# Last expert's rows in a table of their own, the other rows read back and added beforehand, and one batch fewer of products on GpSimd

### What does this kernel compute?

```python
def reference(...):
    x = L0_attn_x                                   # (8, 512, 128)
    xn = _layernorm(x, axis=-1)
    s = _L0_attn_ref(xn, ...)                       # per token: (16 x 8) q, k, v; att = softmax(q k^T) (16 x 16); att v; Wout
    g = _silu(_L0_ffn_ref(xn, ...))
    return x + s * g

# in _L0_ffn_ref, h1 = hidden + projected attention, x = layernorm(h1):
    top_p, top_i = jax.lax.top_k(softmax(x @ router_weight), 2)
    top_p = top_p / jnp.sum(top_p, axis=-1, keepdims=True)
    cap = int(np.ceil(N * K / E * 1.25))            # 1280 rows an expert
    ...                                             # each expert's rows gathered, padded to cap
    fc1 = jax.nn.gelu(jnp.einsum('ech,ehf->ecf', xt, moe_w1))
    fc2 = jnp.einsum('ecf,efh->ech', fc1, moe_w2).reshape(T, H)
    moe_out = jnp.zeros((N, H)).at[padded_tid].add(fc2 * padded_probs[:, None])
    return h1 + moe_out
```

### What does the change do?

The last expert's results are scattered to a new table `last_rows` with one row a token, set to zero beforehand; its row indices are halved on GpSimd. The table of all other experts is read back into `prod` and `qkv_h` once their scatters have landed, and added to h1 (`row_base`, `tail_base`); after the last expert the new table is read, 256 KB a batch, and added (`row_last`, `tail_sum`). The sums are dealt out otherwise: TensorE has one batch, GpSimd three, VectorE four. The second products of batch 7 are made by VectorE, not by GpSimd. In the first round of the attention, `pairs(1, 0)` goes ahead of `differences(0)`, behind a wait for TensorE's sum of the first half of batch 0. ScalarE is given an unread silu before the gates.

```diff
@@ -56,7 +56,7 @@
 OWN_VALUES = 6
 
 KEYS_AMID = ((3,), (4,), (5, 6, 7))
-POOL_SCORES = {5: 0, 6: 2, 7: 4}
+POOL_SCORES = {5: 0, 6: 2}
 BANKS = 3
 
 ORDER = [i // 2 + i % 2 * (E // 2) for i in range(E)]
@@ -68,19 +68,20 @@
 FIRST_EMPTY = 3
 
 EXPONENTIAL_AFTER = {1: 4, 3: 5, 5: 6, 6: 7}
-COPY_AFTER = {0: 6, 2: 7}
+COPY_AFTER = {0: 6}
 TURN_AT = {1: 3, 3: 4, 4: 5}
 OUT_AFTER = {0: 2, 2: 3, 4: 4, 6: 5}
 SUMS_AFTER = {1: 3, 3: 4, 4: 5}
 V_AFTER = {0: 4, 2: 5, 4: 6, 6: 7}
 Q_AFTER = {0: 6, 2: 7}
 
-TAIL_BANKS = 4
-
-PE_ROWS, POOL_ROWS, DVE_ROWS = (0, 1, 2, 3), (5, 6), (4, 7)
-READ_ORDER = (4, 5, 0, 7, 6, 1, 2, 3)
-SILU_ORDER = (4, 0, 5, 7, 1, 6, 2, 3)
-POOL_GATES, DVE_GATES = (5, 0), (4, 1, 2, 3)
+PE_ROWS, POOL_ROWS, DVE_ROWS = (2,), (5, 6, 3), (4, 0, 1, 7)
+BASE_ORDER = (4, 5, 0, 6, 1, 3, 7, 2)
+READ_ORDER = (4, 5, 0, 1, 6, 2, 3, 7)
+SILU_ORDER = (4, 5, 0, 1, 6, 2, 3, 7)
+POOL_GATES, DVE_GATES = (5, 3), (4, 0, 1, 2)
+
+ZEROS = S + S // TOPK
 
 LAST_OUT = (4, 5)
 
@@ -92,6 +93,8 @@
     slots_d = nc.dram_tensor("slot_rows", (SLOTS + S * T * TOPK, ROW), F32, kind="Internal").ap()
 
     expert_d = nc.dram_tensor("expert_rows", (SLOTS + TOPK * CAP + FIRST_EMPTY, D), F32, kind="Internal").ap()
+
+    last_d = nc.dram_tensor("last_rows", ((SLOTS + TOPK * CAP + FIRST_EMPTY + 1) // TOPK, D), F32, kind="Internal").ap()
 
     with ExitStack() as ctx:
         def sb(name, shape, dt=F32):
@@ -174,9 +177,14 @@
         w1_sb = room(flat, 2 * CT * ROW + 5 * CAP, 2, FF)
         w2_sb = room(flat, 2 * CT * ROW + 5 * CAP + 2 * FF, 2, FH, D)
         inner = room(flat, 2 * CT * ROW + 4 * CAP, 2, T)
-        yg = room(flat, 0, S, TT, TOPK, D)
+        yb = room(flat, 0, S, TT, D)
         share = sb("share", [P, 2, T])
 
+
+        def rows_before(s):
+
+            return room(prod if s < S // 2 else qkv_h[:, 0].rearrange("p s c -> p (s c)"),
+                        s % (S // 2) * TT * TOPK * D + (4 * H * H * HD if s < S // 2 else 0), TT, TOPK, D)
 
         def score_pair(s, p):
 
@@ -242,6 +250,7 @@
         gate = sb("gate", [P, TOPK, NT])
         ebase1 = sb("ebase1", [P, E])
         gate_e, to_e, to_at = sb("gate_e", [P, 3, CT]), sb("to_e", [P, 3, CT]), sb("to_at", [P, 3, CT], U32)
+        odd_e = sb("odd_e", [P, CT])
         tot16 = sb("tot16", [P, NT * E], BF16)
         mask16 = sb("mask16", [P, NT, E], BF16)
         scatter_at = sb("scatter_at", [P, TOPK, NT], U32)
@@ -258,12 +267,12 @@
             proj_ready h1_done proj_read spread2_done dev2_done off2_done z2_done row_of_logits
             route diff_done route_exp mask_done tot_ready tot_kept pos_ready index_done empty_clear empty_made zero_out zero_rows scattered
             q_ready q_read k_ready k_kept v_ready v_read q_copied pool_made pool_read outer_ready outer_kept qk_summed rows_turned rows_kept own row_diff row_exp pv_made pv_summed sum_known share_wide sums_turned share_kept ao_done attn_ready attn_done
-            part_ready part_kept told gate_known to_known
-            tail_in tail_sum row_sum pool_row silu_done gate_done res_done pool_gate pool_res""".split()
+            part_ready part_kept told halved gate_known to_known
+            tail_in tail_sum row_sum row_done pool_row pool_done silu_done gate_done res_done pool_gate pool_res""".split()
         W = {n: sem(n) for n in names}
         x_in = [sem(f"x_in{i}") for i in range(TT)]
         w_in, ye_out, y_out = ([sem(f"{n}{i}") for i in range(2)] for n in ("w_in", "ye_out", "y_out"))
-        moe_in = [sem(f"moe_in{i}") for i in range(S)]
+        moe_in, last_in = ([sem(f"{n}{i}") for i in range(S)] for n in ("moe_in", "last_in"))
         xe_in = [sem(f"xe_in{i}") for i in range(2 * 3)]
         block = ctx.enter_context(nc.Block())
 
@@ -358,6 +367,9 @@
                                  empty[:, par, a:a + 1, :].broadcast_to([P, E // 2, ROW])).then_inc(W["zero_out"], 16)
             for s in range(S):
                 sp.dma_start(expert_d[1 + s * E * P:1 + (s + 1) * E * P, :].rearrange("(p a) d -> p a d", p=P),
+                             empty[:, 0, 0:1, 2:2 + D].broadcast_to([P, E, D])).then_inc(W["zero_rows"], 16)
+            for s in range(S // TOPK):
+                sp.dma_start(last_d[s * E * P:(s + 1) * E * P, :].rearrange("(p a) d -> p a d", p=P),
                              empty[:, 0, 0:1, 2:2 + D].broadcast_to([P, E, D])).then_inc(W["zero_rows"], 16)
 
 
@@ -385,11 +397,15 @@
                 sp.wait_ge(W["part_ready"], PARTS * (e + 1))
                 load_weights(e + 2)
 
+            sp.wait_ge(W["row_diff"], S)
             for par in range(2):
-                sp.wait_ge(ye_out[par], 16 * CT * (E // 2))
+                sp.wait_ge(ye_out[par], 16 * CT * (E // 2 - par))
+            for s in BASE_ORDER:
+                sp.dma_start(rows_before(s).rearrange("p a k d -> p a (k d)"),
+                             expert_d[1 + s * T * TOPK:1 + (s + 1) * T * TOPK, :].rearrange("(a p k) d -> p a (k d)", p=P, k=TOPK)).then_inc(moe_in[s], 16)
+            sp.wait_ge(ye_out[1], 16 * CT * (E // 2))
             for s in READ_ORDER:
-                sp.dma_start(yg[:, s].rearrange("p a k d -> p a (k d)"),
-                             expert_d[1 + s * T * TOPK:1 + (s + 1) * T * TOPK, :].rearrange("(a p k) d -> p a (k d)", p=P, k=TOPK)).then_inc(moe_in[s], 16)
+                sp.dma_start(yb[:, s], last_d[s * T:(s + 1) * T, :].rearrange("(a p) d -> p a d", p=P)).then_inc(last_in[s], 16)
 
             def store(s):
                 sp.dma_start(out[s].rearrange("(a p) d -> p a d", p=P), xr[:, s]).then_inc(y_out[s % 2], 16)
@@ -730,13 +746,19 @@
                 dve.wait_ge(W["share_kept"], summed(S - 1) + 1)
                 V.tensor_tensor(k_all[:, S - 1, at], head_bank(S - 1, p)[:, at], share[:, (S - 1) % 2, at], ALU.mult).then_inc(W["ao_done"], 1)
 
-            def row_sum(s):
+            def row_base(s):
 
                 dve.wait_ge(moe_in[s], 16)
-                n = 2 * DVE_ROWS.index(s)
-                V.tensor_tensor(yg[:, s, :, 0, :], yg[:, s, :, 0, :], yg[:, s, :, 1, :], ALU.add).then_inc(W["row_sum"], 1)
+                n, y = 2 * DVE_ROWS.index(s), rows_before(s)
+                V.tensor_tensor(y[:, :, 0, :], y[:, :, 0, :], y[:, :, 1, :], ALU.add).then_inc(W["row_sum"], 1)
                 dve.wait_ge(W["row_sum"], n + 1)
-                V.tensor_tensor(yg[:, s, :, 0, :], yg[:, s, :, 0, :], xn_all[:, :, s, :], ALU.add).then_inc(W["row_sum"], 1)
+                V.tensor_tensor(y[:, :, 0, :], y[:, :, 0, :], xn_all[:, :, s, :], ALU.add).then_inc(W["row_sum"], 1)
+
+            def row_last(s):
+
+                dve.wait_ge(last_in[s], 16)
+                dve.wait_ge(W["row_sum"], 2 * DVE_ROWS.index(s) + 2)
+                V.tensor_tensor(yb[:, s], yb[:, s], rows_before(s)[:, :, 0, :], ALU.add).then_inc(W["row_done"], 1)
 
             def residual_of(s, at, attention, nth):
 
@@ -760,14 +782,18 @@
                 residual_of(S - 1, slice(2 * p * D, 2 * (p + 1) * D), bank[LAST_OUT[p]][:, 0:2 * D], len(DVE_GATES) + 2 + p)
 
             dve.wait_ge(W["zero_out"], 16 * 2 * CT)
-            dve.wait_ge(W["zero_rows"], 16 * S)
+            dve.wait_ge(W["zero_rows"], 16 * ZEROS)
             pairs(0, 0)
             pairs(0, 1)
             for s in range(S):
+                if s == 0:
+                    dve.wait_ge(W["outer_ready"], 1)
+                    pairs(1, 0)
                 if s < S - 1:
                     differences(s)
                 if s + 1 < S:
-                    pairs(s + 1, 0)
+                    if s:
+                        pairs(s + 1, 0)
                     pairs(s + 1, 1)
                 if 0 < s < S // 2:
                     normalize(s - 1)
@@ -780,11 +806,15 @@
                 (own_values if s == OWN_VALUES else values)(s, 1)
                 if s == OWN_VALUES:
                     own_sums(s)
+            for s in DVE_ROWS:
+                row_base(s)
             for p in range(2):
                 normalize_last(p)
-            row_sum(DVE_ROWS[0])
+            for s in DVE_ROWS[:2]:
+                row_last(s)
             gated(DVE_GATES[0])
-            row_sum(DVE_ROWS[1])
+            for s in DVE_ROWS[2:]:
+                row_last(s)
             for s in DVE_GATES[1:]:
                 gated(s)
             gated_late()
@@ -1063,12 +1093,16 @@
 
                 M.matmul(bank[PE_ROWS.index(s)].rearrange("p (a d) -> p a d", a=TT), C["identf"][:], xn_all[:, :, s, :], start=True, stop=False)
 
-            def tail_sum(s):
+            def tail_base(s):
 
                 pe.wait_ge(moe_in[s], 16)
                 for k in range(TOPK):
-                    i = M.matmul(bank[PE_ROWS.index(s)].rearrange("p (a d) -> p a d", a=TT), C["identf"][:], yg[:, s, :, k, :], start=False, stop=(k == TOPK - 1))
-                i.then_inc(W["tail_sum"], 1)
+                    M.matmul(bank[PE_ROWS.index(s)].rearrange("p (a d) -> p a d", a=TT), C["identf"][:], rows_before(s)[:, :, k, :], start=False, stop=False)
+
```

(43 more changed lines are left out.)

### What did one profiled run look like?

How to read it: one execution, slowest core, us unless ns; L and a number is a source line. 1 busy time by engine, 2 the same in 40 slices (tenths; PEclk the granted TensorE clock), 3 DMA queues, 4 the chain that set the end, 5 groups by cost and what they waited for, 6 DMA issues and landing times.

```text
span 382.8 us, 5577 instructions
## 1 busy us (share of the span) xinstructions
PE 296.4 (77%) x1926; PEld 249.5 (65%) x1926; DVE 336.8 (88%) x484; ACT 178.7 (47%) x396; POOL 253.2 (66%) x276
## 2 busy tenths in 40 slices
PE   0657549457944758798997999999999997999791
PEld 0546439456943758797976787967968875667430
DVE  5968999999998769999999999999999958994247
ACT  3647474754561051502114457476755267951130
POOL 2099986695201777777773678688779877777270
PEclk9965858696986697999999999999999999999867
DMA  7499992000000111111114934232432041111776
GB/s 181 108 207 226 259 296 74 0 2 0 3 0 0 50 57 50 56 53 54 56 51 122 291 90 119 77 98 56 141 95 75 27 141 48 48 57 48 251 224 194
DMA packets 53722, 38.13 MB, mean 100 GB/s; under 512 B 5497, under 2 KB 50366, under 8 KB 53694
## 3 DMA queue, kind: packets, MB, share of 16 engines
q1 hardware_dynamic: 49086, 28.25, 28.8%
q0 software_dynamic: 4608, 9.51, 7.3%
HBM read 16.55 MB, written 21.20 MB: 99 GB/s over the span
## 4 chain that ended last, share of the span: by engine, by line
DVE 33%; POOL 26%; PE 15%; issue 13%; SPq 5%; DMA 3%; ACT 3%; DVEq 0%; POOLq 0%; ACTq 0%
POOL expert_rows L1470 15%; POOL prod L1408 7%; DVE prod L333 5%; DVE prod L322 4%; DVE score L502 4%; PE banks L1033 4%; POOL qkv_h L325 4%; DVE qkv_h L322 3%; PE banks L1014 3%; PE banks L1000 2%; DMA flat<-expert_rows 2%; DVE qkv_h L527 2%; SPq L350 2%; PE banks L991 2%; PE banks L887 2%
## 5 line engine op out<-in xcount | busy, mean ns | idle before, releaser
L1470 POOL DMA_INDIRECT expert_rows<-flat,to_at x80 | 79.8, 997 | 26.7 <-issue 21.4
L1442 POOL DMA_INDIRECT slot_rows<-rows_all,scatter_at x64 | 62.0, 969 | 44.6 <-DVE scatter_at L639 25.3
L333 DVE TENSOR_TENSOR prod<-score,banks 128x2048 f32<-128x2048 f32 x28 | 61.9, 2266 | 0.0
L1408 POOL TENSOR_TENSOR prod<-rows_all,block_kv 128x64 f32<-128x64 f32 (+3 forms) x64 | 48.3, 788 | 7.7 <-DVE score L502 7.7
L1033 PE MATMUL banks<-c_identf,prod 128*128 128x128 f32 x448 | 50.1, 273 | 1.0 <-DVE prod L333 1.0
L1033 PEld LDWEIGHTS banks<-c_identf,prod 128*128 128x128 f32 x448 | 49.1, 141 | 1.2 <-DVE prod L333 1.2
L991 PE MATMUL banks<-flat 128*128 128x512 f32 (+1 forms) x96 | 37.6, 533 | 8.0 <-ACT flat L1306 5.2
L1000 PE MATMUL banks<-flat 128*128 128x128 f32 x320 | 37.0, 275 | 0.0
L1000 PEld LDWEIGHTS banks<-flat 128*128 128x128 f32 x320 | 36.8, 192 | 0.3
L991 PEld LDWEIGHTS banks<-flat 128*128 128x128 f32 x96 | 17.1, 189 | 27.1 <-issue 16.4
L887 PE MATMUL banks<-wx,qkv_h 128*128 128x128 f32 x192 | 26.6, 294 | 5.5 <-DVE xn_all L543 3.9
(11 more groups left out here) (211 smaller groups left out, 617.8 us busy)
## 6 DMA issues: line engine op xcount, KB each, us to landing
slot_rows<-prod SPq DMA_DIRECT2D x20, 264.0 KB, 7.3
flat<-slot_rows SPq DMA_DIRECT2D x16, 264.0 KB, 3.5
expert_rows<-prod SPq DMA_DIRECT2D x8, 512.0 KB, 6.0
flat<-expert_rows SPq DMA_DIRECT2D x8, 512.0 KB, 7.4
xn_all<-in_x SPq DMA_DIRECT2D x4, 512.0 KB, 5.2
flat<-in_w SPq DMA_DIRECT2D x16, 128.0 KB, 2.3
out<-rows_all SPq DMA_DIRECT2D x7, 256.0 KB, 3.2
expert_rows<-flat,to_at POOLq DMA_INDIRECT x80, 2.2
```

The costliest lines, as they stand in the source:

```text
L333: return eng.tensor_tensor(value_pair(a // 2)[:, a % 2, :].rearrange("p (g h d) -> p g h d", g=H, h=H), p.rearrange("p h g -> p g h").unsq ...
L1408: Q.tensor_tensor(from_key(0, par, t).rearrange("p l (m d) -> p l m d", d=HD), q[:, :, t * QH:], block_key(h, par, t).unsqueeze(2).broadca ...
L1442: Q.indirect_dma_start(slots_d, bass.IndirectOffsetOnAxis(ap=scatter_at[:, k, n:n + 1], axis=0), z2x[:, h, s, part], None, element_offset= ...
L1470: Q.indirect_dma_start(expert_d, bass.IndirectOffsetOnAxis(ap=to_at[:, e % 3, a:a + 1], axis=0), ye[:, e % 2, a, :], None).then_inc(ye_out ...
```

### What were the times without the change?

| | before |
|---|---|
| time, median of 3 runs | 385.7 us (384.32 to 387.56) |
| the profiled execution's own time | 384.7 us |
| its span in the trace | 382.8 us |
| mean granted TensorE clock | 0.891 |
| TensorE busy | 296.4 us (77%) |
| VectorE busy | 336.8 us (88%) |
| ScalarE busy | 178.7 us (47%) |
| GpSimd busy | 253.2 us (66%) |

### Faster or slower?

New time over old: 0.9897, so faster.

| | before | after |
|---|---|---|
| time, median | 385.19 us (4 runs, 384.32 to 387.56) | 381.66 us (4 runs, 381.06 to 381.95) |
| ratio to before | | 0.9897, 95% interval 0.985 to 0.9944 |
| span of the profiled execution | 382.8 us | 380.1 us |
| its own time | 384.7 us | 381.95 us |
| VectorE busy | 336.8 us (88%) | 349.2 us (92%) |

A forecast was written before the change was run, and what follows sets the result against it. Bounds: VectorE's idle time in the first attention batches and the tail behind the last scatter. Landing near 350.5, reads in near 362, VectorE's end 371.5, store 2.6 us: span near 374, time 376 us, range 371 to 381.5 us.

The forecast's parts named there:

- the product moved into VectorE's idle time: First attention batches: a 4.47 us product fills most of VectorE's 5.75 us idle time; about 3.5 us carried to the end.
- where the first expert waits for its rows: Start of the experts: the place where the rest of the moved product's gain, beyond about 3.5 us, was estimated lost.
- The batch of products taken from GpSimd: GpSimd through the experts: removing 9.99 us of products brings little, its last ten scatters beginning only about 1.2 us after ScalarE.
- the term of 1.5 us for VectorE and GpSimd working at once: Tail after the last read: 1.5 us added for both engines working at once, beside 0.7 us and 7.3 us of operations.
- VectorE's run end at 371.5: Tail: last bytes near 362, then 0.7 us addition, 7.3 us gates and 1.5 us for both engines, giving 371.5.
- the landing of the last expert's rows, put at 350.5: End of the experts: the last scatter lands about 4.7 us sooner, near 350.5 in place of 355.2.
- Half the bytes were read in less time: Reads after the last scatter: half the bytes left, the last in near 362, base reads still occupying the queue.
- The forecast's rival: Tail: base reads collide with the last scatters, delaying VectorE's additions and the last read; about 390 us; slower by over 1%: 0.03.

### Why was the prediction wrong?

**Most of the measured gain, and as far as can be measured all of it, is the product moved into VectorE's idle time.** The forecast gave it 3.5 us. Made alone on the kernel before, the move took 385.88 to 382.68 us (3.2 us, ratio 0.9904, 0.986 to 0.9948); the whole change without it stood at 384.86 against 384.87 us (ratio 1.00, 0.9964 to 1.0037). The mechanism was right, and the size within what these intervals allow. The forecast expected what is lost of it to go where the first expert waits for its rows; ScalarE, which keeps the experts' results, was 3.6 us ahead at the first expert and 2.8 us at the last in the trace of the changed kernel, so part was lost later.

**The batch of products taken from GpSimd was given 1.2 us and brought none.** The forecast compared the start of the last expert's scatters, 341.50, with ScalarE's end, about 340.3. But after the change, with GpSimd waiting for ScalarE, the first scatter still begins 0.77 us behind it (337.48 to 338.25), so only some 0.4 us of that gap was slack. With three batches of products on GpSimd and the moved product, the last ten scatters began at 338.00; with two batches at 338.25.

**The failed step is the term of 1.5 us for VectorE and GpSimd working at once: it measured 5.2 us between the traces and 3.8 us between the times.** The forecast let VectorE's run end at 371.5; it ended at 377.45. Seven VectorE additions and multiplications of 512 elements took 1.64 to 1.75 us each in place of 0.69 us, 7.2 us more, while GpSimd worked on sums and gates of its own. With GpSimd's operations of the tail cut to 4 elements a partition, VectorE's operations were back at 0.69 us, its run ended at 372.81, and the kernel took 377.85 us in place of 381.66 us, inside the range. It then waited 1.74 us for rows and 0.66 us for a silu, so the end moved by less than 7.2 us: from the first read of the last expert's rows to VectorE's end it took 18.2 us in place of 23.4 us. With GpSimd's two gates given to VectorE, 2.8 us more work for it, the kernel took 379.43 us, less than the 381.66 us of the change.

The trace agrees with the Trainium skill in the main: the page SBUF — State Buffer, section "SBUF: two separate sides", says that VectorE operations with two SBUF inputs and GpSimd's SBUF reads take turns on a shared pair of ports as an exclusive lock, held for the whole instruction. VectorE's operations start at 364.05, 365.73 and 367.41 and GpSimd's at 363.55, 365.22 and 367.01: one of each every 1.7 us. That fits their taking turns. As 1.7 us is less than the 1.95 us of one VectorE operation (0.69) and one of GpSimd (1.26) alone, these rows do not show that the whole of each operation is held.

**The second miss is the landing of the last expert's rows, put at 350.5 and come at 354.01.** Of these 3.5 us, 1.8 us are the longer landing (4.03 against 2.24 us), 1.2 us what taking products from GpSimd did not bring, and the other 0.5 us a smaller early gain (3.25 against 3.5 us) and ten scatters that took 0.3 us longer. The longer landing is no clear cost of the change: with the moved product alone, and no base reads, it took 3.91 us. With the base reads cut to a quarter, the landing took 2.75 us and the kernel 380.23 us, 1.4 us less, and the intervals overlap.

**Half the bytes were read in less time, as forecast.** The last of them were put near 362, 11.5 us behind the landing; with GpSimd's operations cut VectorE got them at 364.48, 9.9 us after the reads began. In the kernel before the reads were issued from 355.26 on and the DMA engines were busy with them until about 370.

The end of VectorE's run, 371.5 forecast and 377.45 measured, adds up from single traces: 3.5 us of later landing, 1.6 us less for the reads, 3.7 us more for the two engines' hold-up (5.2 in place of 1.5 us), and 0.3 us more for VectorE's last operations.

**Where did the tail's gain go? Most of it into the hold-up between VectorE and GpSimd, and much of the rest into a later start of the last reads.** The whole change without the moved product took as long as the kernel before. The new tail leaves TensorE the sums of one batch in place of four and gives VectorE four in place of two and GpSimd three in place of two, and these two engines hold each other up. Cutting GpSimd's operations to 4 elements took 3.8 us off the changed kernel (381.66 to 377.85 us; 4.2 us by the ratios to the kernel before), and 2.9 us off the kernel with the old tail and the moved product (382.68 to 379.78 us; 1.5 us by the ratios). So the hold-up is there in the old tail too, and larger in the new by about 1 us or 3 us in these two readings, within overlapping intervals. The traces put the difference higher. From the first read after the last landing to VectorE's end the old tail took 24.4 us with GpSimd's operations and 23.9 us without, the new one 23.4 us with and 18.2 us without. Without GpSimd's part the new tail is thus 5.6 us shorter in the traces, yet the kernel is only 1.9 us faster than with the old tail (2.9 us by the ratios): its first read of the last rows began 2.9 us later (354.58 against 351.73), and its stores ended 4.0 us behind VectorE's last operation in place of 2.7 us. These splits are read from single traces; why the last rows landed later was not settled. The forecast's rival, a slower kernel near 390 us by collision of reads and scatters, did not come about.

### What carries over to other kernels?

When work moves to a moment in which VectorE and GpSimd both work on operations with two inputs in SBUF, do not count their times side by side: count nearly one after the other (a pair took 1.7 us here, alone 0.69 and 1.26 us), and look in the profile for operations of one shape with two durations. A small piece of ready work moved into a real idle gap early in a chain that is busy behind it (here 4.5 us into a wait of 5.75 us) can be worth more than a rebuilt tail. Before crediting slack between two engines, subtract the ordinary delay from one to the other. When two variants were timed at different times, compare each with the kernel timed beside it, and look in the traces whether they differ already before the point that was changed.

### What did the runs show of the hardware that was not expected?

In these traces GpSimd's sums and products stretched only operations of VectorE with two inputs in SBUF. In the kernel before, GpSimd's products ran from 215.40 for 9.02 us, from 253.79 for 9.00 us and from 290.31 for 9.99 us, and VectorE did this meanwhile:

```profile
220.09 4.42 DVE L665 TENSOR_REDUCE score<-prod 128x512 f32<-128x4096 f32 x1
...
253.14 4.42 DVE L333 TENSOR_TENSOR prod<-score,banks 128x2048 f32<-128x2048 f32 x2
257.47 0.68 DVE L724 TENSOR_TENSOR qkv_h<-banks,share 128x512 f32<-128x512 f32 x1
...
290.58 5.31 DVE L684 TENSOR_TENSOR score<-score,hmax 128x1024 f32<-128x1024 f32 x1
```

The first has one input, in SBUF, and took its ordinary 4.42 us. The next two read `banks`, which is PSUM, beside a tile in SBUF, and took their ordinary time. The last reads two SBUF tiles and took 5.31 us, where its three other calls in this kernel take 1.22 to 1.23 us. It ended at 295.89. An estimate from these rows fits that: had it waited for the first of GpSimd's two products (4.5 us each in the undisturbed pairs) to end at 294.8 and then run its 1.22 us, it would have ended at 296.0.

TensorE ran at half clock in the new tail. It stood idle for 3.87 us, waiting for a base read, and then worked at a granted clock of 0.50 (1.2 GHz), from 355 us to the end:

```profile
353.66 2.71 PE L1100 MATMUL banks<-prod,c_identf 128*128 128x512 f32 x4 [3.87 <-DMA prod<-expert_rows]
...
358.30 2.08 PE L1089 MATMUL banks<-c_wout,qkv_h 128*128 128x128 f32 x8
```

The eight projections took 2.08 us, against 1.16 us in the kernel before, where TensorE came to them from work without a gap. VectorE needed them only at 374.47, so they cost nothing here. With GpSimd's operations cut the slow clock showed: TensorE waited for the same base read, ran at 0.52 from 355 us on, and VectorE stood 0.66 us at 368.49 for the silu of TensorE's one batch of sums.
